# The class rows' closing block of a two-layer tower, moved into the drain of the last phase's software pipeline

### Which function is being tuned?

```python
def _L1_attn_ref(minibatch, eta):
    logits = jnp.einsum('bcl,bdl->bcd', minibatch, minibatch)
    logits_new = jnp.max(logits, axis=-1, keepdims=True) - logits
    probs = jax.nn.softmax(logits_new, axis=-1)
    read = jnp.einsum('bcd,bdl->bcl', probs, minibatch)
    return eta * read + minibatch
...
    def _dyn_quant_linear(x, w, b):      # _fake_quant_lastdim: int8 steps, one scale a row
        xq = _fake_quant_lastdim(x)
        wq = _fake_quant_lastdim(w)
        return jnp.einsum('bti,oi->bto', xq, wq) + b
...
    h = _layernorm(vit_embeds, gamma, beta)
    h = _dyn_quant_linear(h, w1, b1)
    h = jax.nn.gelu(h, approximate=False)
    h = _dyn_quant_linear(h, w3, b3)
...
    h = h + _L1_attn_ref(_layernorm(h, axis=-1), L1_attn_eta)
    h = h + _L1_ffn_ref(_layernorm(h, axis=-1), ...)
```

### Which lines change?

The second block is removed. Its instructions become stages of the pipeline that run only for image 31: `class_read`, `class_linear` (TensorE), `class_round`, `class_gelu` (ScalarE), `class_mix`, `class_norm`, `class_hidden`, `class_end` (VectorE), one more power on GpSimd behind its pipeline, and one more store behind the queue's pipeline. The stages have offset -2, so they lie in step 33, `class_end` has -3. Their buffers are slots of `w["ffn"]`, which held the base weights, so that they share none with image 31's stages. Nothing is added to the loop. Both class linear steps now write the accumulator `y`; before, the second wrote `h`.

```diff
@@ -1523,6 +1523,15 @@
         xch, xcl = (hb[:B, n * 512:n * 512 + 512].bitcast(F16) for n in range(2))
         rc, g32 = sb("rc", [B, 1]), warm32
         q16 = ubank[:].rearrange("p a b -> p (a b)").bitcast(BF16).rearrange("p (t k) -> p t k", t=KT)
+        xc3, xc3n, ycl, hcl, ocl = (w["ffn"][:B, 2 + n, :] for n in range(5))
+        qcl = w["ffn"][:B, 7, 0:D // 2].bitcast(BF16)
+        qTcl = w["ffn"][:, 8, 0:KT * B // 2].bitcast(BF16).rearrange("p (t b) -> p t b", t=KT)
+        mvc = sb("mvc", [B, 2])
+        rinvc, esc, amc, sxc, invc, amc2, sxc2, invc2 = (
+            sb(n, [B, 1]) for n in ("rinvc", "esc", "amc", "sxc", "invc", "amc2", "sxc2", "invc2"))
+
+        def last_batch(b):
+            return isinstance(b, int) and b == B - 1
         pt, turns = gram[:, 0:P], ubank[:].rearrange("p a b -> p (a b)")
         def quant_scale(dve, s, tag, done, src, am, sx, inv):
@@ -1611,7 +1620,10 @@
                                      ob[:]).then_inc(s["stored"], 16)
                     pipeline(sp, [(load_row, -1), (turn_q, -2), (turn_m, -1), (load_xt, 1), (load, 1), (store, -3),
                                   (turn_q2, -2), (rows_in, 0), (class_rows, -1)], 6, 28)
+                    sp.wait_ge(s["co"], 1)
+                    sp.dma_start(dram["out"][:, 0, :], ocl).then_inc(s["cstored"], 16)
                     sp.wait_ge(s["stored"], 16 * B)
+                    sp.wait_ge(s["cstored"], 16)
                 @block.tensor
                 def _(pe):
@@ -1716,6 +1728,35 @@
                                 last = pe.matmul(h[:, cols], q2T[:, kt, :], w["w3"][:, kt, cols], start=(kt == 0),
                                                  stop=(kt == KT - 1))
                         last.then_inc(s["d2"], 1)
+
+                    def class_read(b, turn, odd):
+                        if last_batch(b):
+                            pe.wait_ge(s["read"], B)
+                            pe.wait_ge(s["x2_1"], B)
+                            for kt in range(KT):
+                                pe.transpose(y[:B, kt * P:(kt + 1) * P], read[:, kt, :], ident[:])
+                            pe.wait_ge(s["pcol"], B)
+                            pe.wait_ge(s["pTl"], B)
+                            pe.transpose(gram[:B, 0:1], sums[:], ident[0:1, 0:1])
+                            pe.transpose(gram[:B, 1:2], pcc[:], ident[0:1, 0:1]).then_inc(s["crt"], 1)
+
+                    def class_linear(n, wm):
+
+                        def stage(b, turn, odd):
+                            if not last_batch(b):
+                                return
+                            pe.wait_ge(s["cq"], n + 1)
+                            for kt in range(KT):
+                                last = pe.transpose(q16[:, kt, 0:B], qcl[:, kt * P:(kt + 1) * P], w["ident16"][:B, :B])
+                            last.then_inc(s["cqt"], 1)
+                            pe.wait_ge(s["cqT"], n + 1)
+                            for half in range(2):
+                                cols = slice(half * 512, half * 512 + 512)
+                                for kt in range(KT):
+                                    last = pe.matmul(y[:B, cols], qTcl[:, kt, :], w[wm][:, kt, cols], start=(kt == 0),
+                                                     stop=(kt == KT - 1))
+                            last.then_inc(s["clin"], 1)
+                        return stage
                     def class_up(b, turn, odd):
@@ -1748,9 +1789,10 @@
                             pe.matmul(out, hi, carried["xlcTl"][:, kt, :], start=False, stop=False)
                             last = pe.matmul(out, lo, carried["xlcTh"][:, kt, :], start=False, stop=(kt == KT - 1))
                     last.then_inc(s["cu"], 1)
-                    pipeline(pe, [(down, 0), (base(0, 0, 2), 0), (linear1, -2), (base(0, 2, KT), 0), (class_turn, -1), (logits, -1),
+                    pipeline(pe, [(down, 0), (base(0, 0, 2), 0), (class_read, -2), (linear1, -2), (base(0, 2, KT), 0), (class_turn, -1), (logits, -1),
                                   (base(1, 0, 4), 0), (turn_p, -1), (base(1, 4, KT), 0), (read_x, -1), (up(0), 0),
-                                  (read_c, -1), (up(1), 0), (class_up, 0), (linear2, -2)], 6, 28)
+                                  (read_c, -1), (up(1), 0), (class_up, 0), (class_linear(0, "w1"), -2), (linear2, -2),
+                                  (class_linear(1, "w3"), -2)], 6, 28)
                 @block.scalar
                 def _(act):
@@ -1797,9 +1839,24 @@
                         act.wait_ge(s["d1_big"], b + 1)
                         after(act, s["qT"], 16 * b)
                         act.activation(q[:], yb[:], ACT.Copy, bias=-MAGIC).then_inc(s["q"], 1)
+                    def class_round(n, src):
+
+                        def stage(b, turn, odd):
+                            if not last_batch(b):
+                                return
+                            act.wait_ge(s[f"e{n}_big"], 1)
+                            act.activation(qcl, src, ACT.Copy, bias=-MAGIC).then_inc(s["cq"], 1)
+                            act.wait_ge(s["cqt"], n + 1)
+                            act.activation(qTcl, q16[:, :, 0:B], ACT.Copy).then_inc(s["cqT"], 1)
+                        return stage
+
+                    def class_gelu(b, turn, odd):
+                        if last_batch(b):
+                            act.wait_ge(s["chb"], 1)
+                            act.activation(hcl, hcl, ACT.Gelu).then_inc(s["cgelu"], 1)
                     act.wait_ge(s["warm"], 1)
-                    pipeline(act, [(high, -1), (sum_m, -1), (gelu, -2), (exps, -1), (round2, -2), (p_out, -1),
-                                   (exp_row, -1), (round1, -1)], 6, 28)
+                    pipeline(act, [(high, -1), (sum_m, -1), (gelu, -2), (exps, -1), (class_round(0, ycl), -2), (round2, -2),
+                                   (class_gelu, -2), (class_round(1, hcl), -2), (p_out, -1), (exp_row, -1), (round1, -1)], 6, 28)
                 @block.gpsimd
                 def _(pool):
@@ -1820,6 +1877,8 @@
                             pool.wait_ge(s["c2_ve"], 1)
                             pool.tensor_tensor(rc[:], v3[:B], mhalf[:B], ALU.pow).then_inc(s["rc"], 1)
                     pipeline(pool, [(pow3, -1), (pow2, 0), (pow_class, 0)], 6, 28)
+                    pool.wait_ge(s["n3_v"], B + 1)
+                    pool.tensor_tensor(s3[:B], v3[:B], mhalf[:B], ALU.pow).then_inc(s["s3"], 1)
                 @block.vector
                 def _(dve):
@@ -2005,89 +2064,53 @@
                         dve.wait_ge(s["bet"], b + 1)
                         quant_scale(dve, s, "d1", b, yb[:], am, sx, inv)
                         quant_big(dve, s, "d1", b, yb[:], inv)
-                    pipeline(dve, [(norm2, -1), (post2, -3), (low_m, -1), (class_out, -1), (add_o, -3), (class_key, -1), (scale_u, 0),
-                                   (post1, -2), (bias3, -2), (scale2, -2), (lowest, -1), (big2, -2), (class_prob, -1),
+                    def class_mix(b, turn, odd):
+                        if not last_batch(b):
+                            return
+                        xmc, x2c = carried["xmc"], carried["x2c"]
+                        dve.wait_ge(s["crt"], 1)
+                        dve.wait_ge(s["y1"], B)
+                        go(dve.tensor_copy(mvc[:], gram[:B, 0:2]))
+                        go(dve.reciprocal(rinvc[:], mvc[:, 0:1]))
+                        go(dve.tensor_scalar(esc[:], rinvc[:], eta[:B], None, ALU.mult))
+                        go(dve.tensor_scalar(xc3, xmc[:], mvc[:, 1:2], None, ALU.mult))
+                        go(dve.tensor_tensor(xc3, y[:B, :], xc3, ALU.add))
+                        go(dve.scalar_tensor_tensor(xc3, xc3, esc[:], xmc[:], ALU.mult, ALU.add))
+                        go(dve.tensor_tensor(xc3n, xc3, x2c[:], ALU.add))
+                        stats3(dve, s, B, xc3n)
+
+                    def class_norm(b, turn, odd):
+                        if not last_batch(b):
+                            return
+                        dve.wait_ge(s["s3"], B + 1)
+                        go(dve.scalar_tensor_tensor(ycl, xc3n, mv3[:B, 0:1], rows["gamma"][:B], ALU.subtract, ALU.mult))
+                        go(dve.scalar_tensor_tensor(ycl, ycl, s3[:B], rows["beta"][:B], ALU.mult, ALU.add))
+                        quant_scale(dve, s, "e0", 0, ycl, amc, sxc, invc)
+                        quant_big(dve, s, "e0", 0, ycl, invc)
+
+                    def class_hidden(b, turn, odd):
+                        if not last_batch(b):
+                            return
+                        dve.wait_ge(s["clin"], 1)
+                        go(dve.scalar_tensor_tensor(hcl, y[:B, :], sxc[:], w["sw1"][:B], ALU.mult, ALU.mult))
+                        dve.tensor_tensor(hcl, hcl, rows["b1"][:B], ALU.add).then_inc(s["chb"], 1)
+                        dve.tensor_tensor(xc3, xc3n, rows["b3"][:B], ALU.add).then_inc(s["cx3b"], 1)
```

(30 more changed lines are left out.)

### Where does the old version spend its time?

How to read it: one execution, slowest core, us unless ns; L and a number is a source line. 1 busy time by engine, 2 the same in 40 slices (tenths; PEclk the granted TensorE clock), 3 DMA queues, 4 the chain that set the end, 5 groups by cost and what they waited for, 6 DMA issues and landing times. The chain is left out here.

```text
span 1859.0 us, 36470 instructions
## 1 busy us (share of the span) xinstructions
PE 1650.0 (89%) x13835; PEld 1086.9 (58%) x13835; DVE 1438.5 (77%) x3038; ACT 816.4 (44%) x1339; POOL 169.7 (9%) x416
## 2 busy tenths in 40 slices
PE   2587988999999578999999999999999999999852
PEld 1476877878777464555555565555655565555411
DVE  7999777899998552677878787887878787787744
ACT  6699556788888621132323333232323323232320
POOL 1000012222221100000000000000000000000000
PEclk7698988899999668999999999999999999999966
DMA  1254589999999363243533324242433324242210
GB/s 48 48 158 107 143 236 263 288 264 273 262 265 261 121 137 92 43 96 62 103 69 76 93 62 107 60 104 62 91 78 74 96 62 107 57 109 63 63 28 14
DMA packets 353724, 220.58 MB, mean 119 GB/s; under 512 B 299872, under 2 KB 321648, under 8 KB 353648
## 3 DMA queue, kind: packets, MB, share of 16 engines
q1 hardware_dynamic: 353344, 219.42, 47.6%
q10 hardware_dynamic: 304, 0.13, 0.1%
HBM read 76.56 MB, written 71.64 MB: 80 GB/s over the span
## 5 line engine op out<-in xcount | busy, mean ns | idle before, releaser
L1799 ACT ACTIVATE tw_q<-tw_yb 128x1024 bf16<-128x1024 f32 x32 | 33.8, 1057 | 430.8 <-DVE tw_yb L1540 430.8
L1648 PE MATMUL tw_h<-w_quant,tw_qT 128*128 128x512 bf16 x512 | 119.7, 388 | 12.6 <-DMA tw_qT<-tw_q 12.4
L1716 PE MATMUL tw_h<-w_quant,tw_q2T 128*128 128x512 bf16 x512 | 120.7, 391 | 10.3 <-DMA tw_q2T<-tw_q 10.3
L1811 POOL TENSOR_TENSOR tw_s<-tw_v,tw_mhalf 128x1 f32<-128x1 f32 x32 | 48.7, 1520 | 758.7 <-DVE tw_v L1551 758.7
L1771 ACT ACTIVATE tw_hb<-tw_hb 128x1024 f32<-128x1024 f32 x32 | 33.8, 1057 | 157.3 <-DVE tw_hb L1901 157.3
L256 PE MATMUL tok_out<-w_ffn,tok_g 128*128 128x256 f32 x192 | 65.6, 427 | 37.9 <-DVE w_ffn L404 24.9
L1637 PE MATMUL tw_y<-w_ffn,tw_xT 128*128 128x512 f16 x256 | 97.8, 382 | 0.0
L1638 PE MATMUL tw_y<-w_ffn,tw_xT 128*128 128x512 f16 x256 | 97.6, 381 | 0.0
L1639 PE MATMUL tw_y<-w_ffn,tw_xT 128*128 128x512 f16 x256 | 97.5, 381 | 0.0
L1704 PE MATMUL tw_y<-w_ffn,tw_uTh 128*128 128x512 f16 x256 | 97.2, 380 | 0.0
L1637 PE MATMUL tw_y<-w_ffn 128*128 128x512 f16 x256 | 97.0, 379 | 0.0
(11 more groups left out here) (575 smaller groups left out, 4910.5 us busy)
## 6 DMA issues: line engine op xcount, KB each, us to landing
w_quant<-x_scratch SPq DMA_DIRECT2D x64, 512.0 KB, 5.0
x_scratch<-tok_st SPq DMA_DIRECT2D x64, 256.0 KB, 4.3
x_scratch<-w_quant SPq DMA_DIRECT2D x32, 512.0 KB, 3.2
xp_scratch<-w_quant SPq DMA_DIRECT2D x32, 512.0 KB, 5.9
tw_x<-x_scratch SPq DMA_DIRECT2D x32, 512.0 KB, 4.4
out<-tw_ob SPq DMA_DIRECT2D x32, 512.0 KB, 5.0
w_ffn<-in_L_ffn_w SPq DMA_DIRECT2D x32, 256.0 KB, 4.0
w_ffn<-in_L_ffn_W_org SPq DMA_DIRECT2D x8, 512.0 KB, 5.4
```

The lines of the kernel that those rows point to most:

```text
L1648: last = pe.matmul(h[:, cols], qT[:, kt, :], w["w1"][:, kt, cols], start=(kt == 0), stop=(kt == KT - 1))
L1716: last = pe.matmul(h[:, cols], q2T[:, kt, :], w["w3"][:, kt, cols], start=(kt == 0), stop=(kt == KT - 1))
```

### How long did it take before?

| | us |
|---|---|
| median of 3 runs (lowest to highest) | 1867.63 (1864.68 to 1869.03) |
| the profiled execution | 1860.71 |
| its span | 1859.0 |
| TensorE busy | 1650.0 (89%) |
| VectorE busy | 1438.5 (77%) |
| ScalarE busy | 816.4 (44%) |
| from the last image's store issue (1814.41) to the span's end | 44.6 |

### Did it help?

New time over old: 0.9839, so faster.

The median fell from 1866.42 us (4 runs, 1864.68 to 1869.03) to 1836.26 us (4 runs, 1831.55 to 1842.23). The ratio is 0.9839, 95% interval 0.9807 to 0.9871: about 30 us faster. The profiled execution took 1836.05 us, its span is 1834.2 us.

A forecast was written before the change was run, and what follows sets the result against it. No engine is full in the drain; two chains of single waits bound it, and the second was to run in the first's idle time. The span's end falls from 1859.0 to 1829.7; forecast 1838 us, 8 in 10 between 1831 and 1845.

The forecast's parts named there:

- the forecast's own two ends of the span: Span end 1859.0 us before; 1829.7 us expected with the class chain overlapping the drain, about 29.5 us less.
- The mix is free: VectorE in the drain: the 6.8 us class mix fits 7.06 us of idle time, image 31's bias still at 1795.55.
- The class chain sets the end: End of drain: class quantization ends near 1803.5 instead of 1832.8; the chain from there sets the end, 1829.7.
- The microsecond or two: TensorE: image 31's second linear step, about 5 us later, costs the class chain at most this.
- The term that was mis-sized: Class chain from the end of quantization to the span's end: 26.2 us before, expected the same.
- The stated way to a slower kernel: Outside the drain: moved buffers or code cost each image 1.1 us, 35 us in all, giving 1873 us; slower 0.02.

The follow-up runs named there:

- fillers: Changed kernel plus 40 unused TensorE matmuls of 512 columns, 36 ahead of the first class linear step, 4 ahead of the second: 1833.78 us (1 run).

### Why was the prediction right?

The forecast was 1838 us in a range of 1831 to 1845, 29.5 us off the 1867.63 us known then (the forecast's own two ends of the span, 1859.0 and 1829.7 us, are 29.3 apart); the measured median is 1836.26 us, against 1866.42 before. The drain, from VectorE's output instruction for image 30 to the span's end, was to lose 29.3 us and lost 27.4, 73.05 to 45.63. That the median came within 2 us of the forecast is in part luck: the four runs of the changed kernel lie between 1831.55 and 1842.23.

**The main cause.** The class rows' closing chain now runs while the engines wait for image 31. With the same stages in the same block and the same buffers, only put behind image 31 so that nothing overlaps, the kernel took 1862.02 us, and its drain 69.34 us, against 73.05 before and 45.63 with the change. Of the 27.4 us that the drain lost, 23.7 come with the overlap and 3.7, net, with the missing boundary between two blocks and whatever else differs.

**The mix is free.** The forecast put the 6.8 us of the class mix (VectorE's first work of the closing block: mix, residual, mean and variance) into VectorE's 7.06 us of idle time, with image 31's bias no later. That held to a hundredth in these two traces: the bias starts 9.61 us into the drain, 9.60 before. With the mix moved behind the bias, it put 7.5 us into the class rows' path, and the drain was 6.65 us longer; linear steps that happened to take other times there (one of image 31 1.3 us longer, two of the class rows 2.1 us shorter together) make the difference.

**The class chain sets the end.** The forecast took the class quantization to be ready 17.6 us into the drain, and the chain from there as before, with image 31's second linear step, about 5 us later, fitting beside it. It was ready after 17.03 us: VectorE no longer waited the 0.52 us for the class rows' power on GpSimd, which was done before it was needed. Image 31's step started 5.5 us later, counted from the drain's start, and cost the class chain nothing: from VectorE taking up the first class linear step to TensorE starting the second it is 7.99 us, before and after (1839.99 to 1847.98, 1814.05 to 1822.04). The microsecond or two that the forecast allowed for this, outside its sum, did not come. That the class rows' chain ends last is seen in the chain of waits, whose last 33 us are class rows alone, and without any class work the drain was 33.45 us instead of 45.63.

**The term that was mis-sized.** The chain from the class quantization to the end was to take 26.2 us as before; it took 28.6 us (1805.60 to 1834.2). 1.9 us of the 2.4 are TensorE's: the two class linear steps took 6.41 and 6.02 us instead of 5.15 and 5.38. Over these steps, with the small transposes ahead of each, the granted clock was 0.55 and 0.58, against 0.67 and 0.65 before. TensorE had waited 8.6 and 3.6 us ahead of them. With 40 unused matmuls put ahead of the two steps, the clock was 1.00, the steps took 3.63 us each and the drain 40.07 us: the cost of the low clock on this path was shown. Whether the change itself brought the lower clock was not: with the mix moved, the same two steps took 5.04 and 5.31 us, as fast as in the kernel before, so these 1.9 us may be chance. The Trainium skill, "TensorE: Matmul & The Clock Gate", section "Back-to-back issue gap", gives for matmuls of 512 columns taken singly a gap of 512 / 1.2 = 427 ns at the low clock and 512 / 2.4 + 2.5 = 216 ns at the high one. The trace agrees: the weight loads of the first class step, one to a matmul, stand 0.43 us apart for most of it, and at a clock of 1.00 the 16 matmuls took 3.63 us, 0.23 us each. The shorter spacing of about 131 ns that the same section gives for a sustained stream of weight loads and matmuls does not show in these steps. The remaining 0.5 us lies between the last store's issue and the span's end, 3.55 us against 3.05; the store itself landed after 1.9 us in both.

**The stated way to a slower kernel.** The prediction said that a drain run wholly in series would end near the old time, and that the strongest way to a slower kernel was a cost of 1.1 us to every image, 35 us in all. The first was seen with the class stages put behind image 31: 1862.02 us, 4 us below the kernel before. The second did not come: the drain started 2.6 us later in the profile of the changed kernel than before, and between 1.5 and 6.0 us later in the edited ones, not 35 us; each is one trace. That the later starts come from moved code was neither shown nor tried.

Measured by runs, the time fell by 30 us (24 to 36 by the interval), by the drain 27.4 us; the interval holds both.

### What carries over to other kernels?

A closing step that works on gathered rows can be moved into the pipeline's drain, where the engines wait for the last item anyway: look for the idle stretch of the engine that the step needs most, and set its first part there, ahead of the instruction that waits. How much there is to hide is seen by leaving the step out: here the drain was 33.45 us without the class work and 73.05 us before, so 39.6 us, of which the move took 27.4. In this tail TensorE's waits were paid a second time, by the low clock in the steps behind them: with 40 matmuls without use ahead of two steps the drain was 5.6 us shorter (45.63 to 40.07).

### What did the runs show of the hardware?

The same 16 matmuls of 512 columns of a class linear step, behind the same eight transposes, took 5.04 to 6.42 us in the kernels without fillers. TensorE had waited for 13.4 and 7.2 us before 5.15 and 5.38 us, 8.6 and 3.6 us before 6.41 and 6.02 us, 15.1 us before 6.42 us with the class stages behind the images, and 16.1 us before 5.04 us with the mix moved: the longer wait did not go with the slower step. The granted clock did: over the 16 matmuls it was 0.56 for 6.42 us and 0.71 for 5.04 us, and 1.00 for the 3.63 us with fillers. What decides how many of them run at the low level (1.2 GHz) and how many at the high one (2.4 GHz) isn't shown here.

In image 31's second linear step the low clock went away: it took 5.97 us at a granted clock of 0.60 after 10.33 us of waiting before, and 3.63 us at a clock of 1.00 right behind the first class step. The delay of its start by 5.5 us became one of 3.2 us at its end.

VectorE took as long for the 32 class rows as for 128 rows of an image: 1.27 us against 1.28 us for a scale of 1024 columns. So the class block costs VectorE about what an image's does.

From the last store's issue to the span's end it is 3.05 us in the kernel with two blocks and 3.55 us in the changed one (3.5 us in the three edits that keep the class rows). The store landed 1.9 us after its issue in all five, so the half microsecond lies behind its landing. Why was not tried.
